# A graph network on one core: the carry between passes moved into the node products, the first projection in chunks, the second projection's weights loaded earlier

### What does this kernel compute?

```python
def _L0_gnn_ref(embeddings, edge_src, edge_dst, ...):
    h1 = relu(embeddings @ Wp1.T + bp1)
    p1 = _pool_max(h1, edge_src, edge_dst)          # segment_max of h1[src] over dst, 0 without edges
    x = relu(concatenate([embeddings, p1], axis=1) @ Wm1.T + bm1)
    p2 = _pool_max(x, edge_src, edge_dst)
    y2 = relu(concatenate([x, p2], axis=1) @ Wm2.T + bm2)
    x = _layernorm(y2 + x, ln2_g, ln2_b)
    p3 = _pool_max(x, edge_src, edge_dst)
    y3 = relu(concatenate([x, p3], axis=1) @ Wm3.T + bm3)
    return _layernorm(y3 + x, ln3_g, ln3_b)
def _L1_gnn_ref(h, Wq, bq, Wk, bk, Wv, bv, Wo, bo, rows, cols):
    q, k, v = ...                                    # h @ W + b, reshaped to (n, 32, 8 heads), q scaled
    # softmax over the edges of each row, 8 heads; then @ Wo + bo
h = maximum(_layernorm(x), 0); x = x + _L0_gnn_ref(h, src, dst, ...)
h = maximum(_layernorm(x), 0); x = x + _L1_gnn_ref(h, ..., src, dst)
```

### What does the change do?

The first block is gone: the first projection's block now holds the constants (POOL), the lists and the weights of the three layers (POOL's queue), and the rows in seven chunks of up to seven tiles (SP's queue), each with its own semaphore. carry_max is now class Carry, whose parts run at the head of combine's block; the product that spreads the flags is made in the first layer and kept in `blocked`. In combine, transposes and products have three PSUM banks each, and the gathers read their index columns from node_ix instead of copies in nix (finish does the same with node_ix2). The second projection's weights are loaded in the third combine and reordered there by ScalarE. The weights' places in SBUF are shared between layers, and attention's index arithmetic stands beside the second projection's tiles. The core of the diff, with long unchanged parts left out:

```diff
-                    sp.dma_start(X[:, 0:NT - 1, :], x[0:(NT - 1) * P, :].rearrange("(t p) f -> p t f", p=P)).then_inc(s_load, 16)
-                    sp.wait_ge(s_const, 11)
-                    full = (P - 1) * CH
-                    for dest, v in ((src_ix, src), (dst_ix, dst)):
-                        sp.dma_start(dest[0:P - 1, 0:CH], v[0:full].rearrange("(p j) -> p j", j=CH)).then_inc(s_load, 16)
-                        sp.dma_start(dest[P - 1:P, 0:LASTE], v[full:E].rearrange("(p j) -> p j", p=1)).then_inc(s_load, 16)
-                    sp.dma_start(X[0:TAIL, NT - 1, :], x[(NT - 1) * P:N, :]).then_inc(s_load, 16)
-                    sp.dma_start(hist[EMPTY:EMPTY + 1, :], zrow[:, 0:D]).then_inc(s_load, 16)
-                    sp.dma_start(ahist[NOROW:NOROW + 1, :], zrow[:, D:D + STATE]).then_inc(s_load, 16)
-                    sp.wait_ge(s_load, 16 * 12)
-            loads = 12
...
+        s_rows = [sem(f"s_rows{c}") for c in range(NT // UN)]
+        s_lists = sem("s_lists")
+        loads = 6
+        class Start:
...
+            def __init__(self, st, weights):
+                self.weights = weights
...
+            def pool(self, g):
...
+                g.affine_select(out=ident[:, :], in_=ident[:, :], compare_op=ALU.not_equal, fill=1.0,
...
+                whole = (P - 1) // 16 * 16
+                for dest, v in ((src_ix, src), (dst_ix, dst)):
+                    for first, last in ((0, whole), (whole, P - 1)):
+                        g.dma_start(dest[first:last, 0:CH], v[first * CH:last * CH].rearrange("(p j) -> p j", j=CH)).then_inc(s_lists, 16)
+                    g.dma_start(dest[P - 1:P, 0:LASTE], v[(P - 1) * CH:E].rearrange("(p j) -> p j", p=1)).then_inc(s_lists, 16)
+                for dest, source in self.weights:
+                    g.dma_start(dest, source).then_inc(s_lists, 16)
+            def rows(self, sp, c):
+                tiles = min(UN, NT - 1 - c * UN)
+                sp.dma_start(X[:, c * UN:c * UN + tiles, :], x[c * UN * P:(c * UN + tiles) * P, :].rearrange("(t p) f -> p t f", p=P)).then_inc(s_rows[c], 16)
+            def sync(self, sp):
+                for c in range(1, NT // UN):
+                    self.rows(sp, c)
+                sp.wait_ge(s_const, 1)
+                sp.dma_start(X[0:TAIL, NT - 1, :], x[(NT - 1) * P:N, :]).then_inc(s_rows[NT // UN - 1], 16)
...
+            def small(self, sp):
+                sp.wait_ge(s_const, 11)
+                sp.dma_start(hist[EMPTY:EMPTY + 1, :], self.zrow[:, 0:D]).then_inc(s_load, 16)
...
+            def await_rows(self, v, t):
+                if t % UN == 0:
+                    c = t // UN
+                    v.wait_ge(s_rows[c], 16 if c < NT // UN - 1 else 32)
...
-        def project(weights, emit, stores, store_sp, per_out, now, later, begin=None, shuffle=None, scatter=None):
+        def project(weights, emit, stores, store_sp, per_out, now, later, beside=None, scatter=None, start=None):
...
+                    def arrived(i, u):
+                        start.await_rows(v, i * UN + u)
+                        yield from stats(i, u)
...
-                    stages = [(0, stats), (2, recip), (7, finish)]
...
+                    stages = [(0, arrived if start else stats), (2, recip), (7, finish)]
+                    if beside:
+                        stages.append((12, lambda i, u: beside(v), 1))
...
-                    pe.wait_ge(s_misc2.sem, loaded)
-                    if shuffle:
-                        pe.wait_ge(s_dve.sem, s_dve.base + 1)
+                    if start:
+                        pe.wait_ge(s_const, 4)
+                    if now:
+                        pe.wait_ge(s_misc2.sem, loaded)
...
                     def _(sp):
+                        if start:
+                            for c in counts:
+                                sp.sem_inc(c.sem, UN)
+                            start.rows(sp, 0)
                         for dest, source in now:
                             sp.dma_start(dest, source).then_inc(s_misc2.sem, 16)
+                        if start:
+                            start.sync(sp)
                         for dest, source in later:
                             sp.dma_start(dest, source).then_inc(s_load, 16)
                             load_base[0] += 16
+                        if start:
+                            start.small(sp)
...
+        class Carry:
+            def __init__(self, G, blocked, first):
+                self.G, self.blocked, self.first, self.all = G, blocked, first, P * C
                 room = G[0][:, :, :].rearrange("p k f -> p (k f)")
+                self.last = G[UB - 1][:, J - C:J, :]
+                self.made = room[:, 0:self.all]
+                self.scanned = room[:, self.all:(1 + KC) * self.all].rearrange("p (k n) -> p k n", k=KC)
+                self.found = room[:, (1 + KC) * self.all:(1 + KC) * self.all + C * D].rearrange("p (c f) -> p c f", c=C)
+                self.carried = wide.rearrange("p (c x) -> p c x", c=C)[:, :, 0:D]
+                self.m0 = s_misc.base
+            def chains_of(self, ap):
+                return ap.rearrange("p (n c) -> p c n", c=C)
+            def tensor(self, pe):
+                for k in range(KC):
+                    for c in range(C):
+                        t = pe.transpose(self.chains_of(bank[k][:, 0:self.all])[:, c, :], self.last[:, c, k * P:(k + 1) * P], ident[:, :])
+                t.then_inc(s_pe.sem, 1)
+                if self.first:
+                    pe.wait_ge(s_dve.sem, s_dve.base + 1)
+                    pe.matmul(bank[7][:, 0:self.all], ones[:, :], self.made, start=True, stop=True).then_inc(s_pe.sem, 1)
+                pe.wait_ge(s_dve.sem, s_dve.base + self.first + 1)
+                for c in range(C):
                     for k in range(KC):
+                        t = pe.transpose(self.carried[:, c, k * P:(k + 1) * P], self.chains_of(self.scanned[:, k, :])[:, c, :], ident[:, :])
+                t.then_inc(s_pe.sem, 1)
+                pe.wait_ge(s_dve.sem, s_dve.base + self.first + 2)
+            def vector(self, v):
+                chain.link(v.memset(self.scanned[:, :, 0:1], NEG))
+                if self.first:
+                    chain.link(pass_flags(v, flag, self.made, C))
                     v.sem_inc(s_dve.sem, 1)
                     v.wait_ge(s_pe.sem, s_pe.base + 2)
+                    chain.link(v.tensor_scalar(self.blocked[:, :], bank[7][:, 0:self.all], NEG, None, ALU.mult))
+                else:
+                    v.wait_ge(s_pe.sem, s_pe.base + 1)
+                for k in range(KC):
+                    chain.inc(v.tensor_tensor_scan(self.scanned[:, k, 1:self.all], self.blocked[:, 0:self.all - 1], bank[k][:, 0:self.all - 1], NEG, ALU.add, ALU.max))
+                v.wait_ge(chain.sem, chain.base)
+                v.sem_inc(s_dve.sem, 1)
+                v.wait_ge(s_pe.sem, s_pe.base + self.first + 2)
+                v.wait_ge(s_misc.sem, self.m0 + 16 * C)
+                chain.link(v.tensor_tensor(self.found, self.carried, self.found, ALU.max))
+                v.sem_inc(s_dve.sem, 1)
+            def pool(self, g):
+                for c in range(C):
+                    g.indirect_dma_start(self.found[:, c, :], None, hist, bass.IndirectOffsetOnAxis(fix_ix[:, c:c + 1], 0),
+                                         bounds_check=EMPTY - 1, oob_is_err=False).then_inc(s_misc.sem, 16)
+                g.wait_ge(s_dve.sem, s_dve.base + self.first + 2)
+                for c in range(C):
+                    g.indirect_dma_start(hist, bass.IndirectOffsetOnAxis(fix_ix[:, c:c + 1], 0), self.found[:, c, :], None,
+                                         bounds_check=EMPTY - 1, oob_is_err=False).then_inc(s_misc.sem, 16)
+                g.wait_ge(s_misc.sem, self.m0 + 32 * C)
...
+        def node_gathers(blk, pool, table, width, rows_of, carry=None, nodes=None):
             @blk.gpsimd
             def _(g):
                 if nodes:
                     nodes.pool(g)
+                if carry:
+                    carry.pool(g)
                 def gather(i, u):
-                    g.wait_ge(c_ix.sem, c_ix.of(i, u))
+                    t = i * UN + u
                     g.wait_ge(c_T.sem, c_T.of(i - 1, u))
-                    g.indirect_dma_start(pool[:, u, 0:width], None, table, bass.IndirectOffsetOnAxis(nix[:, u:u + 1], 0)).then_inc(s_gat[u].sem, 16)
+                    g.indirect_dma_start(pool[:, u, 0:width], None, table, bass.IndirectOffsetOnAxis(rows_of[:, t:t + 1], 0)).then_inc(s_gat[u].sem, 16)
                 staged(g, NT, UN, [(0, gather)])
-        def place_ix(v, rows_of):
-            def stage(i, u):
-                v.wait_ge(s_gat[u].sem, s_gat[u].base + i * 16)
-                v.tensor_copy(nix[:, u:u + 1], rows_of[:, bass.ds(i * UN + u, 1)]).then_inc(c_ix.sem, 1)
-            return stage
+        class Ahead:
+            FIRST, EVERY = 20, 3
+            def __init__(self, sort):
```

(132 more changed lines are left out.)

101 lines of the change are left out of this document (25 added, 76 removed).

### What does the profiler show before the change?

How to read it: one execution, slowest core, us unless ns; L and a number is a source line. 1 busy time by engine, 2 the same in 40 slices (tenths; PEclk the granted TensorE clock), 3 DMA queues, 4 the chain that set the end, 5 groups by cost and what they waited for, 6 DMA issues and landing times. The chain is left out here.

```text
span 5050.6 us, 25570 instructions
## 1 busy us (share of the span) xinstructions
PE 1141.7 (23%) x4119; PEld 733.5 (15%) x4119; DVE 3350.4 (66%) x6972; ACT 1165.1 (23%) x2657; POOL 3460.4 (69%) x3661
## 2 busy tenths in 40 slices
PE   4333321116233221015222200028700000000005
PEld 3122211114111110004111100015400000000003
DVE  4777777765444444437455533337499999999997
ACT  4233332222222222224222222224200000000001
POOL 0777777764777777765777777753377777777764
PEclk9555555558555555558555555559855555555557
DMA  4566666653666666656666666653477787777773
GB/s 132 191 212 207 215 207 208 212 183 118 214 225 219 219 219 210 208 180 191 219 207 224 223 212 211 213 166 121 147 238 244 242 244 244 244 242 244 243 219 117
DMA packets 331380, 1039.56 MB, mean 206 GB/s; under 512 B 71129, under 2 KB 132198, under 8 KB 297808
## 3 DMA queue, kind: packets, MB, share of 16 engines
q0 software_dynamic: 206896, 619.92, 40.6%
q1 hardware_dynamic: 124320, 418.01, 22.5%
HBM read 649.96 MB, written 388.11 MB: 206 GB/s over the span
## 5 line engine op out<-in xcount | busy, mean ns | idle before, releaser
L493 POOL DMA_INDIRECT G<-tab,ix x2349 | 2230.5, 950 | 725.5 <-issue 687.7
L519 DVE SCALAR_TENSOR_TENSOR G<-tail,pass_lists,G 128x256 f32<-128x256 f32 x1566 | 695.7, 478 | 1278.4 <-DMA G<-tab,ix 1235.6
L1520 POOL DMA_INDIRECT kv<-kvtab,dst_ix x936 | 886.1, 947 | 285.1 <-issue 270.8
L556 ACT ACTIVATE tail<-G 128x512 f32<-128x512 f32 x783 | 471.0, 602 | 1738.0 <-DVE G L519 1697.4
L558 ACT ACTIVATE wide<-G 128x256 f32<-128x256 f32 x783 | 297.1, 379 | 435.6 <-DVE G L519 424.6
L519 DVE SCALAR_TENSOR_TENSOR G<-wide,pass_lists,G 128x256 f32<-128x256 f32 x783 | 372.2, 475 | 0.0
L1709 PE MATMUL trio<-ident,state 128*128 128x128 f32 x6 | 2.0, 430 | 1313.8 <-DVEq L1731 1313.8
L1569 DVE TENSOR_TENSOR kv<-kv,wide 128x3072 f32<-128x3072 f32 x78 | 261.3, 3350 | 35.4 <-DMA kv<-kvtab,dst_ix 33.7
L1585 DVE TENSOR_REDUCE s<-kv 128x96 f32<-128x3072 f32 x78 | 260.9, 3345 | 0.0
L893 PE MATMUL trio<-hot 128*128 128x196 bf16 x783 | 144.2, 368 | 344.5 <-DVE hot L871 344.5
L1659 ACT ACTIVATE wide<-w 128x120 f32<-128x120 f32 x78 | 21.4, 274 | 865.0 <-DVE w L1641 865.0
(11 more groups left out here) (353 smaller groups left out, 3846.0 us busy)
## 6 DMA issues: line engine op xcount, KB each, us to landing
hist<-G SPq DMA_DIRECT2D x261, 1152.0 KB, 4.9
G<-tab,ix POOLq DMA_INDIRECT x2349, 2.9
ahist<-state SPq DMA_DIRECT2D x78, 408.0 KB, 4.2
tab<-o SPq DMA_DIRECT2D x147, 128.0 KB, 1.9
kv<-kvtab,dst_ix POOLq DMA_INDIRECT x936, 3.8
h<-tab SPq DMA_DIRECT2D x98, 128.0 KB, 5.1
G<-tab SPq DMA_DIRECT2D x98, 128.0 KB, 2.3
kvtab<-okv SPq DMA_DIRECT2D x49, 256.0 KB, 2.0
```

The lines of the kernel that those rows point to most:

```text
L493: g.indirect_dma_start(G[b][:, k, :], None, tab, bass.IndirectOffsetOnAxis(ix[:, b, k:k + 1], 0)).then_inc(s_eg[b].sem, 16)
L519: ins = v.scalar_tensor_tensor(out=G[b][:, k, :], in0=state2 if c == 2 else state[:, c, :], scalar=reset[:, at:at + 1], in1=G[b][:, k, :], ...
L556: a.activation(state, of[:, 0:2, :], ACT.Copy).then_inc(c_state.sem, 1)
L1520: g.indirect_dma_start(kvs[n % KB][:, k, :], None, kvtab, bass.IndirectOffsetOnAxis(dst_ix[:, at:at + 1], 0)).then_inc(s_kv[n % KB], 16)
```

### What were the times without the change?

| | before |
|---|---|
| time, median of 3 (lowest to highest) | 5052.32 us (5050.76 to 5053.11) |
| the profiled execution: its time, its span | 5052.56 us, 5050.6 us |
| busy: PE, DVE, ACT, POOL | 1141.7, 3350.4, 1165.1, 3460.4 us |
| granted TensorE clock, mean share of full | 0.567 |
| DMA | 1039.56 MB, 206 GB/s over the span |

### What happened to the run time?

Run time went down by 1.5%.

The kernel takes 4975.59 us (median of 4, 4972.58 to 4977.57) against 5051.54 us beside it: 0.985 of the time before, 95% interval 0.9833 to 0.9867, 76 us less. The profiled execution took 4977.57 us.

A forecast was written before the change was run, and what follows sets the result against it. Gains were expected where little hides behind the work: start, carries with node products, second projection; gather passes and attention stay. Terms -20 -9 -21 -3 -7 = -60 gave 4992 us, range 4962 to 5020.

The forecast's parts named there:

- The start: First projection: with seven row chunks, first tiles begin near 10 us and the end falls from 123 to near 102, -20.
- the 50 us: First projection: time until which DVE stands after seven tiles, rows' passage stretched by the weights on the other queue.
- Products of the layers: Node products in combine: three banks, no index copy, gathers ahead; 1.75 to about 1.6 us a tile, -7 per layer, -21.
- Second projection: Last node gather to first scatter, 34.7 us: about 10 for boundary, weights and reordering, 7 of it won, -7.
- Carries: Last fold to first node gather, 21 us: boundary gone, gathers at once, flag product saved; -3 each, -9.
- Last stage: Last stage of the kernel: it loses the index copy too, -3 us.
- The way to the other side: Start crowded, nothing won; one layer's product matmuls twice as long at lower clock: +80 against -40, near 5090; slower 0.03.

### Why was the prediction right in its direction and range, and which terms were mis-sized?

The time was forecast as 4992 us in a range of 4962 to 5020, by a sum of -60; 4975.59 us were measured. Two places make up most of it: the start, 30.3 of the 75.0 us between the profiled spans, and the products of the three layers with what follows them up to the second projection's first scatter, 38.7. Behind each stands one main cause, and the prediction weighed neither: at the start two edge lists that one DMA engine carried (their split alone took 27.6 us off the kernel before), and in the products copies of index columns that held the gathers back (put back alone, they cost 26.4 us in these stretches).

**The start (-20 forecast, -30.3 measured): right mechanism, wrong reading of the rows before.** The prediction said that the row and list loads hold SyncE's (SP's) queue until 41 us, that with the rows in chunks DVE would stand after seven tiles until the rows have passed, that the weights beside them would stretch that to about 50 us, and that after 42 more tiles, 50 us, the end would fall near 102 (its own terms add up to 100). DVE did stand after seven tiles, for 12.7 us, the 42 tiles took 51 us, and the weights did stretch the rows: with the weights held back until the rows had landed DVE went on at 30.96 us instead of 41.51. The mis-sized term was the 50 us, measured 41.51, because the 41 us under it stood for the rows with the lists, and the change takes the lists off that queue. Before, the rows had landed by about 21 us, at some 350 GB/s; what filled the time from 21 to 52 us were the two edge lists, at some 26 GB/s, a DMA share of 0.07, about one of the 16 engines, with packets that ran one at a time. Each was one transfer of 127 rows, and in the change's new code they go as 112 and 15. With that split alone in the kernel before, the kernel took 5027.37 instead of 5054.97 us (ratio 0.9942, interval 0.9925 to 0.9958), the first tile started at 28.07 instead of 56.14 us, and the first pass's first gather, which ends the start, came at 98.9 us; the whole change has it at 97.4, the kernel before at 127.7. So the split alone wins 28.8 us where the whole change wins 30.3. The Trainium skill says as much: its page "DMA: Bandwidth & Descriptors", section "Why a DMA increments its semaphore by 16 and not by 1", states that a transfer's slowest dimension sets how many of the 16 engines carry it, and that 127 partitions go to one, with an exception for some copies that POOL issues. This trace agrees for the transfers from SP, with its 26 GB/s.

**Chunks and weights.** The chunks, which the change's name speaks of, are worth 12.3 us in the change: with all rows awaited before the first tile the first gather came at 109.7 us, and the gain fell from 76.0 to 64.0 us. The weights beside the rows cost 9.1 us: held back until the rows had landed, the first gather came at 88.3 us, and one execution took 4967.19 us. Together they leave 3.2 us, little beside the lists.

**Products of the layers (-21 forecast; -6.9 and -12.9 measured in layers 1 and 2, some -11 in layer 3): right direction, wrong cause.** The prediction read one row in which PE waited 0.23 us for DVE to empty a bank, and named banks, index copies and gathers that run ahead without weighing them, for about 1.6 us a tile. The rate came to 1.52 us with PE busy for 60.00 of 60 us, 53.54 before. What held PE was mainly the index copy, and not by its own time: DVE took its instructions in order, so a gather waited until DVE came to that tile's copy (the gate). In the second layer of the kernel before PE stood 7.6 us for gathered rows behind the first, and 1.7 us for banks; POOL stood 29.2 us for the copies, in 32 waits. One of the prediction's own rows showed it: the third layer's last node gather had waited 1.20 us for DVE's copy. With the copies put back and three banks kept, the products took 81.1 and 104.3 us in layers 1 and 2, as before the change (80.6 and 104.7), and the kernel 4998.96 us; with the same copies made but awaited by nobody, 74.6 and 94.3, against 73.7 and 91.8 in the change. Over three layers the gate costs 21.6 us by these stretches, DVE's time for the copies about 4.8. With two banks again and no copies the three layers took 8.8 us longer: the third bank counts only once the gathers are free, since with the copies in place it gave nothing in layers 1 and 2. That the term had the right sign is in part luck: the change took the copies out along with the bank that the prediction had read as the limit, and the bank alone, as layers 1 and 2 show, would have won next to nothing.

**Second projection (-7 forecast): right, with a cost that was not foreseen.** With its weights loaded late again, the stretch from the third layer's first node gather to the first scatter grew by 7.9 us, while the third carry (the correction of the maxima between a pass and its products) became 3.1 us shorter. In the change the early loads meet the gathers of the carry's correction, which DVE awaits for 6.5 us instead of 3.4, so the net is 4.7 us. Of the 18.9 us won in this stretch, 7.9 are the weights' and some 11 are left for the products and what else moved there; two banks gave back 1.5 of these and the copies 6.5, and the other 3 are not accounted for.

**Carries (-9 forecast, -4.4 measured): over-sized.** The prediction priced the lost block boundary, the gathers' earlier start and the saved flag product at 3 us each time. The first two carries gave 2.6 us each, from the pass's last gather to the first node gather; the third gave nothing, +0.7, because of the loads just named: without them it too took 2.4 us less than before. No run put a block of its own back, so the share of the boundary is not known.

**Last stage (-3 forecast, -2.4 measured): right in size.** No run put its index copy back, so the cause is not shown there. The way to the other side, that the start is crowded until nothing is won and one layer's matmuls take twice as long at a lower clock, did not come: in the middle of the second layer's products the granted clock is 1.00 before and 0.99 after.

### What carries over to other kernels?

Cut the transfers' rate into short slices before a price is put on a load: here a stretch at 26 instead of 350 GB/s was a transfer of 127 rows on one engine, and splitting it into 112 and 15 rows was the cure. An index that a busy engine copies, in order with its other work, ahead of a gather is a gate, whatever the copy itself takes; read the index in place, and only then ask for more buffers. Loads moved early take their price from what they move beside, here 9.1 us from the rows at the start and 3.1 us from the third layer's correction.

### What was not expected of the hardware?

The transfers of 127 rows on SP's queue ran at some 26 GB/s with almost nothing else moving, when the rows just ahead of them had moved at some 350. On POOL's queue the lists, as 112, 15 and one row, landed 8 to 9.5 us after their issue beside the rows; no run sent them there as 127. A second small thing: POOL's node gathers took 1031 ns each in after against 945 before (147 in each); in the second layer many show 1.2 us. No run was made to find why, and POOL still keeps ahead of PE there: the rows of one tile landed at 2261.1 us and PE took them at 2266.5.
